# Score and row-maximum matmuls split into four column tiles of 32

**Profiler page.** How to read it: one execution, slowest core, us unless ns; L and a number is a source line. 1 busy time by engine, 2 the same in 40 slices (tenths; PEclk the granted TensorE clock), 3 DMA queues, 4 the chain that set the end, 5 groups by cost and what they waited for, 6 DMA issues and landing times.

```text
span 4977.6 us, 124660 instructions
## 1 busy us (share of the span) xinstructions
PE 4586.1 (92%) x50182; PEld 2420.5 (49%) x50182; DVE 3793.3 (76%) x8391; ACT 3219.1 (65%) x6689; POOL 1167.5 (23%) x1484
## 2 busy tenths in 40 slices
PE   5899999999999999999999999999999999999998
PEld 2354545444545544555444554545454455455443
DVE  3777877877877877877877778778778778778774
ACT  1466666666666666666667666666666676666675
POOL 1222222222222222222222222222222222222220
PEclk9999999999999999999999999999999999999999
DMA  2244343343342343343443433443433433434421
GB/s 45 49 84 74 61 81 57 68 85 70 64 81 52 73 85 62 70 69 62 79 83 62 71 63 62 84 76 62 78 56 68 85 68 66 67 60 79 84 51 36
DMA packets 185392, 340.39 MB, mean 68 GB/s; under 512 B 69376, under 2 KB 119168, under 8 KB 180720
## 3 DMA queue, kind: packets, MB, share of 16 engines
q1 hardware_dynamic: 184816, 332.42, 37.0%
HBM read 38.85 MB, written 37.75 MB: 15 GB/s over the span
## 4 chain that ended last, share of the span: by engine, by line
PE 42%; SPq 27%; DVE 17%; issue 4%; DMA 4%; ACT 3%; POOL 3%; ACTq 0%; POOLq 0%; DVEq 0%
SPq L506 14%; SPq L507 13%; PE misc L682 12%; PE mxp L682 11%; PE score L682 9%; DVE max_pair L1114 5%; PE acc_a L682 5%; PE acc_b L682 4%; DMA k_rows<-split_h 3%; DVE rest L1079 2%; DVE xn L1032 2%; DVE max_side L1114 2%; DVE max_set L1114 2%; POOL split_l L629 2%; ACT split_h L918 1%
## 5 line engine op out<-in xcount | busy, mean ns | idle before, releaser
L952 ACT ACTIVATE probs<-score 128x512 f32<-128x512 f32 (+2 forms) x5120 | 2550.6, 532 | 936.2 <-PE score L682 894.8
L1114 DVE TENSOR_REDUCE max_pair<-mxp 128x1 f32<-128x384 f32 (+1 forms) x3840 | 1975.8, 572 | 804.5 <-PE mxp L682 798.7
L682 PE MATMUL score<-q_rows,k_rows 104*128 104x256 bf16 (+3 forms) x9216 | 1715.7, 273 | 140.4 <-ACT probs L952 118.7
L682 PE MATMUL mxp<-k_rows,q_rows 96*128 96x384 bf16 (+3 forms) x10752 | 1440.4, 278 | 107.4 <-DMA k_rows<-split_h 86.8
L682 PEld LDWEIGHTS score<-q_rows,k_rows 104*128 104x128 bf16 x9216 | 713.2, 99 | 1164.2 <-ACT probs L952 578.3
L682 PE MATMUL acc_a<-probs,v_tok 128*17 128x256 f32 (+4 forms) x15360 | 986.6, 340 | 3.5 <-DVE turned L1135 1.5
L682 PEld LDWEIGHTS mxp<-k_rows,q_rows 96*128 96x128 bf16 (+1 forms) x10752 | 683.6, 105 | 501.3 <-DVE max_pair L1114 142.4
L682 PE MATMUL acc_b<-probs,v_tok 128*17 128x256 f32 (+2 forms) x8704 | 530.9, 316 | 0.3 <-ACT probs L952 0.3
L629 POOL TENSOR_TENSOR split_l<-rest,split_m 128x384 bf16<-128x384 f32 x384 | 353.4, 927 | 665.6 <-DVE split_m L1082 407.9
L682 PEld LDWEIGHTS acc_a<-probs,v_tok 128*17 128x17 f32 x15360 | 333.5, 96 | 336.9 <-issue 224.4
L918 ACT ACTIVATE split_h<-misc,qk_b 128x384 bf16<-128x384 f32 x384 | 223.0, 581 | 336.7 <-PE misc L682 166.8
(11 more groups left out here) (78 smaller groups left out, 3118.4 us busy)
## 6 DMA issues: line engine op xcount, KB each, us to landing
q_rows<-split_h SPq DMA_DIRECT2D x768, 72.0 KB, 2.6
k_rows<-split_h SPq DMA_DIRECT2D x768, 72.0 KB, 2.6
x_in<-in_x SPq DMA_DIRECT2D x32, 1152.0 KB, 6.6
k_rows<-split_m SPq DMA_DIRECT2D x512, 72.0 KB, 2.6
q_rows<-split_m SPq DMA_DIRECT2D x512, 72.0 KB, 2.6
out<-x_old SPq DMA_DIRECT2D x96, 384.0 KB, 2.3
v_tok<-v_tok SPq DMA_DIRECT2D x256, 102.0 KB, 5.0
k_rows<-split_l SPq DMA_DIRECT2D x256, 72.0 KB, 2.6
```

Of the source, the lines that this page charges most:

```text
L682: return nc.tensor.matmul(o, lhsT, rhs, start=start, stop=stop, skip_group_check=True)
L952: nc.scalar.activation(probs[s % 2][:, j, 0:w], score[n % 2][:, 0:w], ACT.Exp).then_inc(s_ex, 1)
L1114: nc.vector.tensor_reduce(dst, src, AX.X, ALU.max, negate=True).then_inc(s_mr, 1)
```

**Old kernel.**

| | before |
|---|---|
| median of 3 runs | 4972.29 us (4968.36 to 4988.23) |
| profiled execution | 4979.36 us, span 4977.6 us |
| PE busy | 4586.1 us, 92%, 50182 matmuls |
| PEld busy (weight loads) | 2420.5 us, 49%, 50182 loads |
| DVE busy | 3793.3 us, 76% |
| ACT busy | 3219.1 us, 65% |
| POOL busy | 1167.5 us, 23% |
| chain that ended last | PE 42%, SPq 27%, DVE 17% |
| PE waits for probabilities (ACT) | 118.7 us |
| PE waits for rows loaded by DMA | 86.8 us |

**Reference program.**

```python
xf = x.transpose(0, 2, 3, 1)
qkv = xf @ w_qkv.T + b_qkv                      # 8 heads, d = 16
...
k9 = concatenate([kp[:, :, i:i + nh, j:j + nw] for i in range(3) for j in range(3)], axis=4)
attn = einsum('bhxyqd,bhxykd->bhxyqk', q * scale, k9)
attn = where(vmask, attn, -1e9)
attn = softmax(attn, axis=-1)
out = einsum('bhxyqk,bhxykd->bhxyqd', attn, v9)
out = out @ w_proj.T + b_proj
```

**Patch.** Each score matmul and each row-maximum matmul becomes a loop over slices of 32 weight columns, each with its own weight load, the same moving data and its own 32 output partitions. A matmul of 128 weight columns becomes four, one of 64 becomes two. That makes 9216 score matmuls into 36864 and 10752 row-maximum matmuls into 30720. The fp32 pieces and the output matmuls stay as they were.

```diff
+TILE = 32
...
+            def mm_tiles(o, lhsT, rhs):
+
+                m = lhsT.shape[-1]
+                for c in range(0, m, TILE):
+                    last = mm(o[c:c + TILE, :], lhsT[:, c:c + TILE], rhs)
+                return last
...
-                        last = mm(t[:, at:at + w], q[:, (b * NW + c) * PAIR:(b * NW + c + 1) * PAIR],
+                        last = mm_tiles(t[:, at:at + w], q[:, (b * NW + c) * PAIR:(b * NW + c + 1) * PAIR],
                                   k[:, (b * NW + lo) * PAIR:(b * NW + lo) * PAIR + w])
...
-                            last = mm(t[M * half:M * half + M, at:at + w], row_tokens(q, qb, qp, c, 1), row_tokens(k, kb, kp, lo, cnt))
+                            last = mm_tiles(t[M * half:M * half + M, at:at + w], row_tokens(q, qb, qp, c, 1), row_tokens(k, kb, kp, lo, cnt))
...
-                        last = mm(t[:, at:at + cnt * PAIR], k[:, (b * NW + kc) * PAIR:(b * NW + kc + 1) * PAIR],
+                        last = mm_tiles(t[:, at:at + cnt * PAIR], k[:, (b * NW + kc) * PAIR:(b * NW + kc + 1) * PAIR],
                                   q[:, (b * NW + qc) * PAIR:(b * NW + qc + cnt) * PAIR])
...
-                        last = mm(t[:, at:at + cnt * M], row_tokens(k, kb, kp, kc, 2), row_tokens(q, b, qp, qc, cnt))
+                        last = mm_tiles(t[:, at:at + cnt * M], row_tokens(k, kb, kp, kc, 2), row_tokens(q, b, qp, qc, cnt))
```

**Effect.** Change in run time: +3.2%.

The kernel became slower: 5137.48 us median of 4 runs (5123.11 to 5144.68) against 4977.55 us for the kernel before (4968.36 to 4988.23), a ratio of 1.0317 with a 95% interval of 1.0284 to 1.035. The forecast was 4710 us.

What follows compares the result with a forecast made beforehand. TensorE, busy 92% of the span, was taken as the bound. Pairs at 42 ns bring scores and maxima from 3156 to 2839 us, 320 us less, 260 kept after new waits: 4710 us, 8 times in 10 between 4420 and 5020 us.

Steps and rivals of the forecast that it cites:

- the row loads take as long as before: VectorE, ScalarE and row loads of unchanged length give back some TensorE savings as new waits; 260 of 320 us kept.
- a little over 200 us of waits: TensorE's waits for probabilities and for loaded rows, beside its being busy 92% of the span.
- The price of a pair of load and matmul: Tiled scores and row maxima on TensorE: 42 ns taken per pair, expected 35 to 50 ns, break-even 47 ns.
- the forecast's low price, 36 ns: Output matmuls: 24 pairs took 0.86 us in one undisturbed run; at this price scores and maxima take 2433 us.
- the gain of 320 us: Scores and row maxima on TensorE: 2839 us at 42 ns a pair, against 3156 us before.
- Scores, maxima and outputs sharing one array shape: On TensorE, part of the 320 us saving, as only the fp32 pieces then change the shape; no separate size.
- The rival that the forecast named: TensorE: single-tile weight loads don't hide, 55 ns a pair, adds 560 us, about 5530 us; slower by over 0.5%: 0.23.

**Why the prediction was wrong.**

The forecast was 4710 us, faster by 5%. The kernel took 5137.48 us, slower by 3.2% (2.8 to 3.5%).

- Main cause: the row loads became longer, and they pace this kernel. The change doubled the fetches of TensorE's instructions (397 packets to 769), and a packet that falls into a row load holds up one of the copies that lay out the rows of q and k, 5.0 per load instead of 2.5. A unit's row load became 34.4 us long instead of 32.4; over 64 units that is about 128 us of the 160, if each load counts in full. The kernel before took 127 us more when its row loads were lengthened to 34.5 us by three idle copies, with TensorE's work untouched; the changed kernel gave back all but 0.73% of the 3.2% when three copies were left out.
- The step that failed most was the forecast's assumption that the row loads take as long as before. It gave no reason; the load's own instructions are indeed the same. The chain that ended last had given SyncE's queue 27% of the span, more than any engine but TensorE, and the forecast made no use of that share.
- The forecast also took TensorE, busy for 92% of the span, for the bound, with a little over 200 us of waits as the only slack. With a third of the row copies left out the kernel before took 4672.47 us, 6% less, with the same matmuls. Those small waits marked the places where the row load set the time, and stretches at half the clock came with them: 234 us before, 13 us with the shorter loads.
- The price of a pair of load and matmul: forecast 42 ns, where 47 ns was taken as even, the price at which nothing is gained. The two are not on one scale. The 47 ns came from group times, which count overlaps twice; the forecast's low price, 36 ns, came from starts in a run of output matmuls, which do not. If each matmul of the traces is charged only with the time by which it moves the end of TensorE's work on, scores and maxima took 2356 us before and 2384 us after: 34.9 ns a pair is even, and 35.3 ns was measured (an estimate, as the profile models the ends of matmuls). So the gain of 320 us on them was not there. With a third of the copies left out, at full clock, they took 2304 us untiled and 2291 us tiled, 13 us less.
- Scores, maxima and outputs sharing one array shape does save: with a third of the copies left out and by the same count, the outputs took 976 us instead of 1141, 165 us less. But the fp32 pieces (projections, convolution), most of which keep the whole array, took 1168 us instead of 1042, 127 us more; together with the 13 us this leaves 52 us, by which TensorE's busy time fell. The Trainium skill says in "TensorEngine Tiling (Array Packing)", under "Key Properties", that a change of the tiling mode drains TensorE. The runs fit that: the q and k projection went from 524 to 549 ns, and with nearly all pieces tiled too TensorE's busy time fell by 211 us, although that run changes the width of the pieces as well.
- The rival that the forecast named, tile loads that pace TensorE at 55 ns a pair and 5530 us, had the right side for the wrong reason: TensorE's busy time rose by 12 us of 160. Even 211 us less of it, with the pieces tiled, left the time at 5126.21 us. The 12 us hide two opposite effects, less work and more time at half the clock, and the parts nearly add up: longer loads alone gave 78 us more idle and 56 us more busy time, tiling with a third of the copies left out gave 63 us more idle and 52 us less busy time, and the change with full loads gave 148 and 12 us.
- What stays open: with its row load cut back to 32.5 us the changed kernel is still 0.73% slower than before, and with a third of the copies left out 0.3% slower than the kernel before so cut. Its idle time grows there by more than its work shrinks; the runs don't separate why. Nor did a run change the fetches alone: that a fetch holds up a copy rests on their meeting in time and on three counts, 397, 769 and 844 packets (the last with the pieces tiled) beside loads of 32.4, 34.4 and 35.1 us.

**What to carry to other kernels.**

Before pricing a saving on the busiest engine, look for a transfer chain that the program order can't outrun: short waits that recur once per iteration can mean that the engine is paced by it, and work taken off the engine then turns into idle time. Instructions are traffic too: here nearly twice the pairs on TensorE made a row load of 32.4 us 2.0 us longer, so a split into more, smaller instructions can have a price even where the engine itself hides it. And a price is only comparable with a break-even that was counted the same way. A direct test is cheap: lengthen the suspected transfer by a few idle copies, and shorten it by as many.

**What the runs showed that was not expected.**

A fetch of 16384 bytes of instructions went with a row copy that held SyncE's queue for 1.38 instead of 0.59 us, though the packets of the instruction queue take only 1.0% of the DMA engines' time. Pauses of TensorE cost more than their length: in the kernel before with longer row loads its idle time rose by 78 us and its busy time by 56 us for the same instructions, together with 150 us more at a granted clock of 0.5. And four tiles of 32 with bf16 scores were no slower on TensorE than the whole array: 4435.2 us busy against 4487.3 with a third of the row copies left out, at four times the score matmuls.
